# Five first parts in flight in a two-layer decoder, and tile loads that do not wait for a store

### Which function is being tuned?

```python
x = _layernorm(x + _L0_attn_ref(x, ...), axis=-1)               # 16 heads of 8, logits with hash-bucket affinities; MLP 128-512-128
x = _layernorm(x + _L0_xattn_ref(x, ctx_1024, ctx_1024, ...), axis=-1)   # 16 heads of 8 on a context
x = _layernorm(x + _L0_ffn_ref(x, ...), axis=-1)                # 8 experts, the best one alone, 128-512-128
x = _layernorm(x + _L1_attn_ref(x, ...), axis=-1)               # causal, relative positions
x = _layernorm(x + _L1_xattn_ref(x, ctx_1024, ctx_1024, ...), axis=-1)   # 16 heads of 64, softmax over the queries' axis
x = _layernorm(x + _L1_ffn_ref(x, ...), axis=-1)                # 4 experts, the best two, all four computed
return x
```

### What was edited?

The number of unit slots becomes 5, and the second parts use 4 of them. The fifth slot's large tiles are pieces of one SBUF tensor, `late`, which later takes layer 1's large weights: a new job "l" loads them once the fifth slot's last first part is over, and TensorE waits for them at the first `w_q` step. Layer 1's small weights are loaded with the early ones. A tile's result goes to `ty` (the buffer of the transposed input, `txT`) and not to `tx`, so a tile's loads wait for the computation of the slot's last tile (`ty`) and no longer for the landing of its store; instead ScalarE waits for that landing before it writes `txT`. The clears read their zeros from a tile's weight buffer of 512 columns, so that a piece has 472 elements and not 1888; the second half's clear is issued by ScalarE behind its first five units' worth of steps, and not at the start. The two waits for the start's loads move from SyncE to GpSimd. The order strings of all engines and the list of banks are new (not shown).

```diff
-SLOTS = 4
+SLOTS = 5
+B_SLOTS = 4
...
-CLEAR = max(f for f in range(1, E1 * F + 1) if BUCKET // P * D % f == 0)
+CLEAR = max(f for f in range(1, F + 1) if BUCKET // P * D % f == 0)
...
 def jobs():
-    units = [("a", n) for n in range(UNITS)] + [("b", n) for n in range(UNITS)]
-    yield from (Job(kind, n, k % SLOTS, k // SLOTS) for k, (kind, n) in enumerate(units))
+    at = (UNITS % SLOTS) % min(B_SLOTS, SLOTS)
+    units = [("a", n, n % SLOTS) for n in range(UNITS)] + [("l", 0, SLOTS - 1)]
+    units += [("b", n, (at + n) % min(B_SLOTS, SLOTS)) for n in range(UNITS)]
...
-        ww = [sb(f"ww{n}", [P, H * DK]) for n in "qkv"]
-        wwo = sb("wwo", [P, NCH, P])
-        g_w1, g_w2 = sb("g_w1", [P, E1, F]), sb("g_w2", [P, FC, E1, P])
+        late = sb("late", [P, 8192])
+        ww = [late[:, 1024 * k:1024 * (k + 1)] for k in range(3)]
+        wwo = late[:, 3072:4096].rearrange("p (c d) -> p c d", c=NCH)
+        g_w1 = late[:, 4096:6144].rearrange("p (e f) -> p e f", e=E1)
+        g_w2 = late[:, 6144:8192].rearrange("p (c e d) -> p c e d", c=FC, e=E1)
...
-        cleared = g_w1[:].rearrange("p e f -> p (e f)")
+        cleared = tw1[SLOTS][:]
...
+                if s == "late":
+                    before = BEFORE[u, at.turn]
+                    at.wait_ge("placed", 0, None, before)
+                    sp.wait_ge(sem["saved", u], 16 * earlier(job, "a"))
+                    sp.wait_ge(sem["scattered", u], 16 * TU * earlier(job, "a"))
+                    for dst, src in loads_b:
+                        sp.dma_start(dst, src).then_inc(sem["weights_b"], 16)
...
                     before = BEFORE.get((u, at.turn))
                     if before:
-                        sp.wait_ge(sem["out_done", u], 16 * at.turn)
+                        at.wait_ge("ty", 0, None, before)
...
-                    sp.dma_start(bucket[bass.ds(row, P)], tx[u][:]).then_inc(sem["out_done", u], 16)
+                    sp.dma_start(bucket[bass.ds(row, P)], ty[u][:]).then_inc(sem["out_done", u], 16)
...
-            for h in range(HALVES):
+            def clear(h):
                 rows_of = bucket[h * BUCKET:(h + 1) * BUCKET].rearrange("(p t) d -> p (t d)", p=P)
                 act.dma_start(...)
+
+            clear(0)
...
                 if s == "t_x":
                     at.wait_ge("tx_ps")
+                    if at.turn:
+                        act.wait_ge(sem["out_done", u], 16 * at.turn)
                     done(activate(txT[u][:], here[:, 0:P], ACT.Identity, scale=col("lnf_g"), bias=col("lnf_b")), "tx")
...
             for at, (s, i, job) in enumerate(STEPS_OF["act"]):
+                if at == len(OWN["act"]["a"]) * SLOTS:
+                    clear(1)
...
                 if (s, i, job) == FIRST_B["pe"]:
+                    pe.wait_ge(sem["bias_dup"], 32)
+                if (s, i, job) == FIRST_WQ:
                     pe.wait_ge(sem["weights_b"], WB)
-                    pe.wait_ge(sem["bias_dup"], 32)
```

More of the change, by code:

```diff
@@ L80 @@
        *norm_steps(L_O6), ("store", 0)],
+    l=[("late", 0)],
 )
 TAKES_PART = dict(
-    sp="load ctx save t_load t_store store",
+    sp="load ctx save t_load t_store store late",
     pe="xT proj projv hash hashT scores maxT scoresT shift pv headsT out m_hidden m_out route rank gateT t_x t_hidden "
@@ L117, in jobs @@
 def jobs():
-    units = [("a", n) for n in range(UNITS)] + [("b", n) for n in range(UNITS)]
-    yield from (Job(kind, n, k % SLOTS, k // SLOTS) for k, (kind, n) in enumerate(units))
+    at = (UNITS % SLOTS) % min(B_SLOTS, SLOTS)
+    units = [("a", n, n % SLOTS) for n in range(UNITS)] + [("l", 0, SLOTS - 1)]
+    units += [("b", n, (at + n) % min(B_SLOTS, SLOTS)) for n in range(UNITS)]
+    turn = [0] * SLOTS
+    for kind, n, slot in units:
+        yield Job(kind, n, slot, turn[slot])
+        turn[slot] += 1
     yield from (Job("t", n, SLOTS + n % TSLOTS, n // TSLOTS) for n in range(HALVES * TILES))
@@ new lines @@
+    sp=("01234012304101022313244300141022133424300411202133244030451655166556625566025566535661553665564655266455665056"
+        "63550665561655466155665256605526655636551663556542430041120213324430011560556655661556655665566552266556655663"
+        "35566255665566556655660035566556655661105566556651662262333000111222333000111222333000111222333000111222333000"
+        "1112223330001112301"),
+    pe=("00010021122112200011000101201102312014300103312311401002243101120310012410204120221301203144033121223123030020"
+        "20231233423240014423123342344130334014434300342144034302024123442040041041221140340014013130303014011201023342"
+        "20140112012241311234221213312042231213030240122032332432400442312334234141313134234403430112003423440340024144"
+        "01200404114032001404131302340031011021023322014011201242414141201223121344033120122312330242234033232442310334"
+        "23241413012331434430430110034234403402024242403400140412231140340014011302001231101022014311201024241340114212"
+        "21321344033412351521256340306263023352351256113262464523345205632643463235050354616443065450315060634206354543"
+        "15014062264260454004515640614261515403154606042612015335035106011062650152035262601426051510352312644614621512"
+        "21535612631463535120351626214634235005205326233264652354205464623146253532054034611631643534435056346031605053"
+        "42053646431601405225425046400461654051425114034001224313103301011010201301123212104204120244412122312134403312"
+        "01223123030242234033232442310334232414130123314344304301100342344034020241044001404114020043410313102040210110"
+        "21023110102213013113123121302003121222212232322233333033335335566036121125556060625051560610612102205152625622"
+        "26222135000505630265356510000000631615356333353333311161616351516161561112022505566621552156062652515026060000"
+        "20650005031536366206521652116511111311222253252526236365225352326360605051563263260333330352560650633323305252"
+        "22620265220622135511560602613000030001361616000130333331033313323221010211111112022111201000002100020030332121"
+        "32222222313322231211111321113110100323203333333020033302322222032220221211030310000000131100013033333103331332"
+        "32210102111111120221112010000021000200303321213222222231332223121111132111311010032320333333302003330232222203"
+        "22202212110303100000001311000130333331033313323221010211111112022111201000002100020030332121322222223133222312"
+        "11111321113110100323203333333020033302322222032220221211030310000000131100013033333103331332322101021111111202"
+        "21112010000021000200303321213222222231332223121111132111311010032320333333302003330232222203222022121103031000"
+        "00001311000130333331033313323221010211111112022111201000002100020030332121322222223133222312111113211131101003"
+        "23203333333020033302322222032220221211030310000000131100013033333103331332322101021111111202211120100000210002"
+        "00303321213222222231332223121111132111311010032320333333302003330232222203222022121103031000000013110001303333"
+        "310333133310110111101111111000000000000111111111111111"),
@@ new lines @@
+    act=("01020013420101221001210120102120310430013021110330401214311031024021242200103044211213122030020310230133243020"
+        "12324231343412304441340431424330243210402200431224040414030133014013341102130340102014121240132224123214202113"
+        "02104323003321400232324231341134234112443041312343034240402341000240104203044130432101331104233010102014124412"
+        "01244022132414012131202323012433302343203132241321043411443201134343034240224034022300410242340414030101340211"
+        "13012103141002410432124422103440213121515224306036323301515323116624323522560463235004546264431504531603432653"
+        "45410162204602400355461064251404356406021253310513011466052150362010645015132364421624122055163261453121506126"
+        "24345003253023316625435206423261523530406114364134425536046315034352634641015220450240036645105424014030422133"
+        "10131103410131203120104402421244022132414012131202302301243330234320313224132104341144301413234303442022400400"
+        "14301040403413302410111021010101230121320123012001123221222323233332323335356601123125351660525606120201502256"
+        "26222225001050260336552300030161365105333333333161061112515611631201520512661552136605025106600000051205306360"
+        "12365265211111111022225253216220635253662052530063263213333305356261233032552260262222220515316016033000023001"
+        "06361302033333313333010221201011111112302011300000020000121332312122222223013122011111131111232003023233333330"
+        "12023312222220222230311013030000000123130023333331333301022120101111111230201130000002000012133231212222222301"
+        "31220111111311112320030232333333301202331222222022223031101303000000012313002333333133330102212010111111123020"
+        "11300000020000121332312122222223013122011111131111232003023233333330120233122222202222303110130300000001231300"
```

(105 more changed lines are left out.)

92 lines of the change are left out of this document (removed).

### What does the profiler show before the change?

One profiled execution on the slowest core, in us unless ns is written; L12 is line 12 of the kernel. 1 busy time (PEld: TensorE's weight loads), 2 busy tenths in 40 slices (PEclk: granted clock), 3 DMA queues, 4 the chain that ended last, 5 costly groups with the idle time before them and its releaser, 6 DMA issues.

```text
span 3465.0 us, 115403 instructions
## 1 busy us (share of the span) xinstructions
PE 2985.1 (86%) x50121; PEld 2348.3 (68%) x50121; DVE 2337.4 (67%) x5925; ACT 1503.5 (43%) x3306; POOL 912.5 (26%) x734
## 2 busy tenths in 40 slices
PE   4787888877778778887888889999999999999997
PEld 3665666655556666665677777777777777777776
DVE  5367666676755566667754555777877777778775
ACT  2233333333333333343344444555555555555553
POOL 3134333333322223334311111221222122212210
PEclk9878978787888788888888889999999999999998
DMA  9300000000121221102122221000000000000000
GB/s 359 132 14 14 12 16 12 15 15 12 53 60 49 62 65 54 55 22 70 43 71 68 81 76 42 11 11 14 14 10 12 14 14 10 12 14 14 10 10 6
DMA packets 160668, 142.96 MB, mean 41 GB/s; under 512 B 24941, under 2 KB 141680, under 8 KB 160168
## 3 DMA queue, kind: packets, MB, share of 16 engines
q1 hardware_dynamic: 150920, 88.51, 9.1%
q10 hardware_dynamic: 5152, 38.67, 2.7%
q0 software_dynamic: 4096, 8.40, 0.8%
HBM read 78.75 MB, written 56.57 MB: 39 GB/s over the span
## 4 chain that ended last, share of the span: by engine, by line
PE 53%; DVE 23%; SPq 6%; DMA 6%; issue 5%; ACT 4%; POOL 1%; ACTq 1%; DVEq 0%; POOLq 0%
PE ps L1417 7%; PE ps L1262 5%; PE ps L1362 5%; DMA tb<-in_e_b 3%; PE ps L1408 3%; PE ps L1367 3%; DVE smax L1061 3%; PE ps L1344 3%; PE ps L1382 3%; PE ps L1246 2%; PE ps L1224 2%; PE ps L1286 2%; PE ps L1171 2%; DVE big L1064 2%; DVE smax L926 2%
## 5 line engine op out<-in xcount | busy, mean ns | idle before, releaser
L649 POOL TENSOR_TENSOR big<-kT,qmask 128x1024 f32<-128x1024 f32 x96 | 181.9, 1895 | 698.9 <-ACT kT L723 554.2
L1262 PEld LDWEIGHTS ps<-vz,big 64*64 64x64 f32 x12288 | 228.1, 157 | 60.5 <-issue 58.1
L1417 PE MATMUL ps<-xT,g_w 128*128 128x256 f32 x1024 | 263.6, 408 | 0.6 <-ACT big L771 0.3
L1262 PE MATMUL ps<-vz,big 64*64 64x9 f32 x12288 | 237.3, 214 | 17.5 <-issue 9.1
L1433 PE MATMUL ps<-g_w,big 128*128 128x128 f32 x2048 | 239.9, 278 | 0.0
L1417 PEld LDWEIGHTS ps<-xT,g_w 128*128 128x128 f32 x1024 | 202.6, 205 | 50.9 <-issue 19.2
L1433 PEld LDWEIGHTS ps<-g_w,big 128*128 128x128 f32 x2048 | 233.8, 194 | 4.0 <-issue 0.2
L747 ACT ACTIVATE big<-ps 128x1024 f32<-128x1024 f32 x192 | 185.9, 1022 | 98.1 <-PE ps L1246 98.0
L789 ACT ACTIVATE big<-ps,cols 128x256 f32<-128x256 f32 x512 | 208.6, 476 | 17.4 <-PE ps L1417 13.8
L663 POOL TENSOR_TENSOR big<-big,dmask 128x512 f32<-128x512 f32 x96 | 99.9, 1041 | 362.7 <-ACT big L742 362.7
L879 DVE SCALAR_TENSOR_TENSOR rstd<-mv,rstd 128x2 f32<-128x2 f32 x320 | 83.2, 260 | 161.5 <-ACT rstd L706 156.0
(11 more groups left out here) (239 smaller groups left out, 7232.8 us busy)
## 6 DMA issues: line engine op xcount, KB each, us to landing
tw<-in_e_w SPq DMA_DIRECT2D x156, 256.0 KB, 3.0
bucket<-g_w ACTq DMA_DIRECT2D x2, 18880.0 KB, 78.4
tx<-bucket SPq DMA_DIRECT2D x78, 64.0 KB, 1.8
tb<-in_e_b SPq DMA_DIRECT2D x78, 64.0 KB, 3.2
bucket<-tx SPq DMA_DIRECT2D x78, 64.0 KB, 1.6
xb<-in_x SPq DMA_DIRECT2D x32, 128.0 KB
big<-in_ctxT SPq DMA_DIRECT2D x32, 128.0 KB, 2.2
x_kept<-xa SPq DMA_DIRECT2D x32, 128.0 KB, 1.8
```

What stands on the lines that cost most here:

```text
L649: done(pool.tensor_tensor(kexp[u], kT[u][:].unsqueeze(1).broadcast_to((P, QUAD, UT)), mask, ALU.mult), "kexp")
L1262: m = mm(bank(b + bb)[S * h:S * (h + 1), f], probs[u][r, t, S * (2 * c + h):S * (2 * c + h + 1)], vz[u][r, t, 2 * c + h, :], start=True, s ...
L1417: m = mm(bank(b)[:, UT * (c % 2):UT * (c % 2 + 1)], g_w1[:, e, P * f:P * (f + 1)], xT[u][:], start=True, stop=True)
```

### What were the times without the change?

| what | value |
|---|---|
| median of 3 executions | 3468.72 us (3452.6 to 3478.57) |
| profiled execution, its own time | 3466.7 us |
| its span in the trace | 3465.0 us |
| TensorE (PE) busy | 2985.1 us, 86% |
| VectorE (DVE) busy | 2337.4 us, 67% |
| ScalarE (ACT) busy | 1503.5 us, 43% |
| GpSimd (POOL) busy | 912.5 us, 26% |
| chain that ended last | PE 53%, DVE 23%, SP queue 6%, DMA 6%, issue 5%, ACT 4% |
| the two clears of `bucket` | 18880.0 KB each, 78.4 us to landing (median) |

### What was expected?

No engine is full in the first parts; in-order engines wait for one another. Savings of 215 us (idle time and clock) less 30 us for clears and 25 us for order leave 160 us: 3310 us predicted, range 3220 to 3425 us.

### Did it help?

New time over old: 0.9322, so faster.

| | before | changed |
|---|---|---|
| median | 3471.16 us, 4 executions | 3234.61 us, 4 executions (3228.16 to 3234.94) |
| ratio | 1 | 0.9322, 95% interval 0.9283 to 0.936 |
| profiled execution | 3466.7 us, span 3465.0 us | 3228.16 us, span 3226.4 us |

The kernel is 236.6 us faster. The forecast was 3310 us, in the range of 3220 to 3425 us; the gain is half as large again as the 160 us that the sum gave.

The account below looks back on a forecast made before the run.

Parts of the forecast that it names:

- The main cause: First parts: a fifth unit gives each engine other work in the gaps where in-order engines wait, saving 60 and 90 us.
- TensorE's idle time in the first parts: 173 to 881 and 881 to 1693 us: TensorE from 82 and 80% busy to about 90%, saving 60 and 90 us.
- the stretch behind them: From 1693 to 2117 us: TensorE is idle for another 63 us, of which 35 us would be saved.
- The clock: Stretches before 2117 us: a denser TensorE is granted more clock, 2% of 1590 busy us, some 30 us saved.
- The store's landing: Tile loads, 881 to 1693 us: the load queue's 53.2 us wait for a store falls away, counted within the 90 us.
- The clears: Scatter-buffer clears in smaller pieces: the first may still hold ScalarE's queue, the second falls among first parts; 30 us charged.
- the way to end slower: Each clear holds ScalarE about 120 us, fifth unit gains only 60 us: about 3550 us; chance of over 1% slower 0.09.
- The order: Whole kernel: 25 us charged for an order that fits the chip less than hoped.
- The second parts: From 2117 us on: TensorE 97% busy at clock 0.98, four units still in flight, so no change expected.

### Why was the forecast right in its direction and short in its size?

**The main cause.** More units in flight, in an order made for them, fill and speed up TensorE in the first parts. They took 1648.7 us and take 1486.6 us, 162 of the 237 us. With four slots and the old orders, but the tile loads and clears as changed, they took 1623.5 us and the kernel 3415.5 us. So 181 us of the total came only with the fifth slot, its order and what makes room for them. The shares don't add up: the tile loads and clears gained 59 us together in the old kernel, but taken back one at a time from the changed one they cost 59 and 30 us. In two pairs of runs whose orders were made by one rule, with five units allowed in flight or four, the fifth was worth 65 and 75 us of the first parts; in the pair with 65 us the order for four also lay farther from the tuned one. With five units in an order and bank list that only lie near the tuned ones, the kernel took 3412.1 us, 177.5 us more than the changed kernel. That is almost the whole 181 us. Its first parts are still 34.3 us shorter than those of the four-slot kernel with the old orders (1589.2 against 1623.5), but its second parts are 48.4 us longer (1389.1 against 1340.7), so that the total is the same. Whether an order for four slots as good as the new one exists was not tried: that the gain comes from unit and order together is shown, how it divides between them is not.

**That TensorE's idle time in the first parts is what there is to win.** Right in kind, too large in size. The forecast took 60 and 90 us of idle time from the first parts and 35 us from the stretch behind them, with TensorE at about 90%. It reached 85.4% in the first parts (from 80.7%), and the idle time fell by 102 us there and by 32 us in the stretch behind them, where the last tiles mix with second parts (63.8 to 32.2). Nearly as much was lost again in the second parts, where idle time rose by 29.5 us.

**The clock.** This is the term that was mis-sized most: "I take 2%, some 30 us". For the same 50121 matmuls TensorE's busy time fell by 115.5 us, 71.9 us of it in the stretches that the forecast meant, although these held 329 more matmuls. The granted clock rose from 0.83 to 0.87 in the first parts and from 0.86 to 0.96 in the stretch with the last tiles. In the first parts, where the matmuls are the same in number, busy time fell to 0.955 of what it was (1270.09 by 1330.19), and the old clock is 0.954 of the new: the clock accounts for it. A wait taken away pays twice here: once as idle time and once as faster matmuls around it. The clearest case is the wait for a store's landing: put back alone, in the same order, it cost TensorE 33.2 us of idle time and 29.5 us of busy time. The granted clock of a stretch is a mean of two levels, 1.2 and 2.4 GHz. The Trainium skill, "TensorE: Matmul & The Clock Gate", section "What's actually happening", has these two levels and says that recent activity sets which one is granted; by that, the traces of the first parts agree (busy 80.7% at 0.83 before and 85.4% at 0.87 changed; 82.5% at 0.85 and 81.6% at 0.83 for the pair of orders near the tuned one). The mean busy share of a stretch does not tell its clock alone, though: in the second parts TensorE went from 95.6 to 93.3% busy, and the clock from 0.98 to 0.99.

**The store's landing.** Right in kind. The forecast named the wait and counted it within its 90 us, without a size of its own. With it put back alone the kernel took 3293.7 us, 59.1 us more, 24.6 us in the first parts and 39.7 us in the stretch with the last tiles. The wait that the trace of before showed on the load queue was 53.2 us. TensorE's own wait for tile loads went from 133.9 to 9.1 us, but most of that is not the store's: with the store wait put back it is 46.4 us, and without the store wait but with four slots and the old orders it is 108.2 us. In orders near the tuned one it is 17.1 us with five in flight and 32.1 us with four, so it is mostly the new order that brings the loads early enough.

**The clears.** Wrong in its reading of the row. ScalarE's queue was held 30.11 us over the two clears of before, and the forecast took that for the price of issuing them. It feared that finer pieces would cost more, charged 30 us for the one moved, and gave four times the row for each clear as the way to end slower. (The 3550 us of that way do not follow from its own figures: two clears of 120 us in place of 30.11 us, less 60 us gained, give about 3620 us if nothing hides them.) But the two clears took 0.63 and 29.44 us in the trace of before: only the second was held, behind the first. Alone, each clear holds the queue for 0.6 us, in pieces a quarter the size. So the term had the wrong sign: with the second clear moved, the first unit's transpose came 19.0 us earlier. With both clears issued at the start the queue was held 49.81 us and the kernel took 3264.4 us, 29.8 us more.

**The order.** 25 us were charged for an order that fits the chip less than hoped. Each stretch is shorter than before, but the second parts show such a cost: 29.5 us more of idle TensorE, covered by fewer matmuls and a higher clock. How much an order can cost is said by the run whose orders lay near the tuned ones, at 177.5 us more: this was the largest risk in the change, and the forecast had 25 us for it.

**The second parts.** Right in total: they were expected to stay, and went from 1343.9 to 1329.8 us with 17963 matmuls in the stretch against 18290, which is 73.5 ns for each before and 74.0 ns changed. Inside, more idle time (59.6 to 89.0 us) stands against less busy time (1284.3 to 1240.8 us).

The sum was 185 us of idle time and 30 of clock, less 55 of costs: 160 us. Measured, it is 123 us of idle time and 115 us of busy time. The 123 us are net: 19 us at the start, 102 us in the first parts and 32 us in the mixed stretch, less 29.5 us in the second parts. The forecast took the saved idle time too large, and the clock too small and the costs too high. These errors partly cancel, and that the result lies within the range owes something to that.

### What carries over to other kernels?

Where TensorE runs below its full clock, price a removed gap at more than its length: here 115 us of busy time went with 123 us of idle time, and 29.5 with 33.2 us for one wait alone. In a kernel whose engines follow a fixed order, a change of the number of units in flight and the order are one change; put a control with another order beside it before the gain is ascribed to either, as changes to 445 of TensorE's 2474 entries, to fewer on the other engines, and to most of the bank list were worth 177 us. When two DMAs of one queue show a mean issue time, look at each: a long second one may be standing behind the first, as here (0.63 and 29.44 us). Spaced by 240 us, each held the queue for about 0.6 us.

### What did the runs show of the hardware that was not expected?

**VectorE held by GpSimd.** A normalization has three small scaling operations. The first costs more in the changed kernel; its group, before and changed:

```profile
L879 DVE SCALAR_TENSOR_TENSOR rstd<-mv,rstd 128x2 f32<-128x2 f32 x320 | 83.2, 260 | 161.5 <-ACT rstd L706 156.0
```

```profile
L913 DVE SCALAR_TENSOR_TENSOR rstd<-mv,rstd 128x2 f32<-128x2 f32 x320 | 133.0, 416 | 149.6 <-ACT rstd L735 149.1
```

The longest took 5.06 us (1.85 us before), where the shortest takes 0.13. The timeline around it, changed kernel:

```profile
815.59 5.06 DVE L913 SCALAR_TENSOR_TENSOR rstd<-mv,rstd 128x2 f32<-128x2 f32 x1
...
815.88 1.05 POOL L687 TENSOR_TENSOR late<-late,dmask 128x512 f32<-128x512 f32 x1
...
816.88 1.89 POOL L673 TENSOR_TENSOR big<-kT,qmask 128x1024 f32<-128x1024 f32 x1
...
818.73 1.89 POOL L676 TENSOR_TENSOR big<-qT,qmask 128x1024 f32<-128x1024 f32 x1
...
820.68 0.16 DVE L914 SCALAR_TENSOR_TENSOR rstd<-rstd 128x2 f32<-128x2 f32 x1
...
821.73 0.69 PE L1173 MATMUL ps<-ident,xn 128*128 128x128 f32 x2 [4.69 <-DVE xn L927]
```

It ends at 820.65 us, with the last of three GpSimd operations that ran back to back (818.73 + 1.89 = 820.62). TensorE then starts on this unit's `xn` at 821.73 us, after 4.69 us of idle time. The Trainium skill, "SBUF — State Buffer", section "Who interferes with whom", describes such an exclusive lock of one port pair between VectorE and GpSimd; by that, the trace agrees. The first operation's 50 us more of VectorE time (133.0 less 83.2) is a price that the forecast did not have; over all three it is 38.8 us (249.8 to 288.6), as the third got cheaper. It goes mostly with the new orders and less with five units in flight: with four slots and the old orders the first operation took 86.0 us, and in the near-tuned orders 127.5 us with five units and 118.7 us with only four, in a kernel no faster than the one before (3473.57 us). It was not tried alone.

**Finer pieces and the queue.** A second clear behind the first held the queue for 29.44 us with 1888-element pieces and for about 49 us with 472-element ones, while the first one landed after 53.6 us and, alone in the changed kernel, after 59 us. Behind another clear, pieces a quarter the size hold the queue longer, but far from four times as long; the clear in front was held for 0.63 and 0.64 us in either size.
